# Moving one gamma multiply of a hidden-layer normalisation from VectorE to GpSimd

## What was changed

For n = 1, VectorE now runs `normalise_h` (the form that n = 0 uses) in place of `centre_h`; GpSimd runs `gamma_h` for n = 1 in the next step of its own loop, behind `feed_scale`; and `shift_h` on VectorE adds beta with a tensor_tensor and no longer multiplies by the reciprocal deviation. In `bias`, the wait before `hf[1]` is written again is on `z_done`.

```diff
                     if b > 0 and c % HCH == 0:
-                        dve.wait_ge(z_done[n] if n == 0 else gam_done[n], b)
+                        dve.wait_ge(z_done[n], b)
...
-                def centre_h(b, n):
-                    dve.wait_ge(h_mean[n], b + 1)
-                    if b == 0:
-                        dve.wait_ge(rows_in[1], 16)
-                    else:
-                        dve.wait_ge(hq_done[n], 2 * b)
-                    dve.scalar_tensor_tensor(hz[n][:, :], hf[n][:, :], neg_mean[n][:, 0:1], gam_bc[:, :], ALU.add, ALU.mult
-                                             ).then_inc(gam_done[n], 1)
-
                 def shift_h(b, n):
                     dve.wait_ge(gam_done[n], b + 1)
-                    dve.wait_ge(h_rstd[n], 2 * b + 2)
                     if b == 0:
                         dve.wait_ge(rows_in[2], 16)
-                    dve.scalar_tensor_tensor(hz[n][:, :], hz[n][:, :], hrstd[n][:, 0:1], bet_bc[:, :], ALU.mult, ALU.add
-                                             ).then_inc(bet_done[n], 1)
+                    dve.tensor_tensor(hz[n][:, :], hz[n][:, :], bet_bc[:, :], ALU.add).then_inc(bet_done[n], 1)
...
                     if live(i - 5):
-                        centre_h(i - 5, 1)
+                        normalise_h(i - 5, 1)
...
                     if live(i - 4):
                         feed_scale(i - 4)
+                    if live(i - 6):
+                        gamma_h(i - 6, 1)
                     if live(i - 5):
                         hidden_scale(i - 5, 0)
                         gamma_h(i - 5, 0)
```

## The computation

```python
def _L1_ffn_ref(x, w1, b1, gamma, beta, w2, b2):
    B, S, D, F = (4, 256, 256, 1024)
    ...
    h = bitlinear(x, w1, b1)            # 256 -> 1024
    h = jax.nn.gelu(h, approximate=False)
    h = layernorm(h, gamma, beta)       # (h - mu) * rsqrt(var + EPS) * gamma + beta
    return bitlinear(h, w2, b2)         # quantises h by its row maximum, 1024 -> 256
...
x = x + jnp.tanh(g_xattn[1]) * _L1_xattn_ref(_layernorm(x, axis=-1), ctx_2048, ...)
x = x + jnp.tanh(g_ffn[1]) * _L1_ffn_ref(_layernorm(x, axis=-1), ...)
```

## Where the time went without the edit

| what | value |
|---|---|
| time, median of 3 | 1526.48 us (1525.99 to 1530.7) |
| profiled execution: its time, its span | 1530.7 us, 1528.9 us |
| busy over the span: PE, DVE, ACT, POOL | 1369.9, 1001.0, 834.9, 482.8 us |
| busy from 1440 to 1460 us: PE, DVE, ACT, POOL | 14.42, 18.48, 16.28, 10.60 us |
| `shift_h`, L1714, on DVE: mean of 8 | 1278 ns |
| `hz` times gamma for n = 0, L1822, on POOL: mean of 8 | 2348 ns |

### One profiled run, no edit

One profiled execution on the slowest core, in us unless ns is written; L12 is line 12 of the kernel. 1 busy time (PEld: TensorE's weight loads), 2 busy tenths in 40 slices (PEclk: granted clock), 3 DMA queues, 4 the chain that ended last, 5 costly groups with the idle time before them and its releaser, 6 DMA issues. The chain is left out here.

```text
span 1528.9 us, 25814 instructions
## 1 busy us (share of the span) xinstructions
PE 1369.9 (90%) x9850; PEld 978.1 (64%) x9850; DVE 1001.0 (65%) x1781; ACT 834.9 (55%) x1168; POOL 482.8 (32%) x462
## 2 busy tenths in 40 slices
PE   3999999999999999999996569999899999767764
PEld 3747648467485574664843558888778888655542
DVE  4487685885966958759667544444445555568996
ACT  3494783955937739469385223334223333247886
POOL 1031121211321213022200325545435455425543
PEclk9999999999999999999998579999989999888886
DMA  7845908539268184491740554444424343200000
GB/s 216 277 164 178 323 12 293 209 96 333 79 209 298 36 296 177 139 330 39 247 167 1 173 152 108 108 108 108 109 72 108 96 120 85 70 1 1 14 14 28
DMA packets 113283, 213.88 MB, mean 140 GB/s; under 512 B 43736, under 2 KB 82656, under 8 KB 111136
## 3 DMA queue, kind: packets, MB, share of 16 engines
q1 hardware_dynamic: 112256, 209.92, 43.4%
q0 software_dynamic: 928, 2.62, 0.6%
HBM read 147.20 MB, written 65.31 MB: 139 GB/s over the span
## 5 line engine op out<-in xcount | busy, mean ns | idle before, releaser
L572 ACT ACTIVATE probs<-ps 128x1024 f32<-128x1024 f32 (+1 forms) x416 | 413.8, 1027 | 33.1 <-PE ps L464 33.1
L719 DVE TENSOR_SCALAR probs<-probs,prob_max 128x1024 f32<-128x1024 f32 (+1 forms) x416 | 335.9, 821 | 69.9 <-ACT probs L572 64.5
L479 PE MATMUL ps<-probs,vaug 128*32 128x256 f32 (+1 forms) x3328 | 264.2, 391 | 8.9 <-DVE probs L719 8.6
L1196 DVE TENSOR_TENSOR hu<-sg,wb 128x512 f32<-128x512 f32 x96 | 99.4, 1035 | 203.9 <-ACT sg L1069 195.3
L464 PEld LDWEIGHTS ps<-qstk,kstk 64*128 64x128 f32 (+1 forms) x1664 | 120.1, 180 | 165.2 <-ACT probs L572 116.1
L464 PE MATMUL ps<-qstk,kstk 64*128 64x256 f32 (+1 forms) x1664 | 205.4, 326 | 2.5 <-ACT probs L572 2.5
L1241 POOL TENSOR_TENSOR h_lo<-hw,h_hi 128x512 fp32r<-128x512 f32 x96 | 125.4, 1306 | 223.9 <-ACT h_hi L1071 223.9
L1071 ACT CAST h_hi<-hw 128x512 fp32r<-128x512 f32 x96 | 59.6, 621 | 199.9 <-DVE hw L1200 199.9
L540 ACT ACTIVATE ek<-ps 128x256 f32<-128x256 f32 (+1 forms) x104 | 39.8, 383 | 162.3 <-PE ps L384 162.3
L987 PE MATMUL ps<-whi_d,h_hi 128*128 128x256 f32 x392 | 112.2, 286 | 6.3 <-POOL h_lo L1241 6.3
L479 PEld LDWEIGHTS ps<-probs,vaug 128*32 128x32 f32 (+1 forms) x3328 | 66.3, 108 | 72.1 <-DVE probs L719 21.9
(11 more groups left out here) (232 smaller groups left out, 2792.6 us busy)
## 6 DMA issues: line engine op xcount, KB each, us to landing
kstk<-kparts SPq DMA_DIRECT2D x16, 3202.0 KB, 11.7
kparts<-kpart SPq DMA_DIRECT2D x64, 400.5 KB, 5.5
kparts<-kpart SPq DMA_DIRECT2D x64, 400.0 KB, 6.0
wb<-wT_rows SPq DMA_DIRECT2D x34, 384.0 KB, 5.0
ctxT_raw<-ctxT SPq DMA_DIRECT2D x16, 800.5 KB, 8.1
ctx<-ctx SPq DMA_DIRECT2D x8, 1536.0 KB
wb<-wT_rows SPq DMA_DIRECT2D x34, 256.0 KB, 4.7
qstk<-qparts SPq DMA_DIRECT2D x16, 512.0 KB, 5.1
```

Of the source, the lines that this page charges most:

```text
L479: mm = pe.matmul(ps[32 * j:32 * j + 32, c:c + S], vaug[0:n, t, h * VW:h * VW + 32], probs[0:n, u % PROBS, COL[j]:COL[j] + S], start=(t == ...
L572: act.activation(probs[0:n, u % PROBS, :], ps[0:n, c:c + 2 * BANK], ACT.Exp).then_inc(exp_done, 1)
L719: dve.tensor_scalar(probs[0:n, u % PROBS, :], probs[0:n, u % PROBS, :], PROB_MIN, w["prob_max"][0:n, c:c + 1], ALU.max, ALU.min).then_inc( ...
L1196: dve.tensor_tensor(hu[:, :], sg[:, s % 2, :], wb[p][:, s // 2, (s % 2) * BLK:(s % 2 + 1) * BLK], ALU.mult).then_inc(weighted, 1)
```

## On the chip

Slower: a run takes 0.69% more time than it did.

| kernel | time, us (median, lowest to highest) | ratio to before, 95% interval |
|---|---|---|
| before, with the runs made beside | 1527.6 (1525.99 to 1530.7) | |
| changed | 1538.42 (1537.5 to 1539.79) | 1.0069 [1.0049, 1.0089] |

The changed kernel is 10.8 us slower. Its profiled execution took 1537.55 us, with a span of 1535.6 us.

A forecast was written before the change was run, and what follows sets the result against it. The prediction took VectorE to bound the tail's step. Six steps at about 1.9 us (11.4 us), then about 1.1 and 0.4 us, were summed as some 12.5 us to 1539 us; it predicted 1538.5 us, range 1530 to 1542.

The forecast's parts named there:

- VectorE bounds the step of the tail: Tail: VectorE is busy 18.48 of 20 us, and the chain of waits runs down its queue.
- Normalising in place of centring, and GpSimd's reciprocal deviation earlier, give 0.44 us a step: Tail, VectorE: centring of 1.25 us becomes normalisation of 0.81; scale_y's reciprocal deviation also comes 0.44 us earlier.
- The multiply starts just as scale_y does, and goes first: Tail, GpSimd: the new multiply, right behind the reciprocal deviation, starts with scale_y, whose first instruction then stands still.
- The hold is as long as the multiply, 2.34 us: Start of scale_y: its first instruction stands still until the 2.34 us GpSimd multiply ends; the queue moves back too.
- The net of a step, forecast as 1.9 us: Tail steps where scale_y meets the multiply: 2.34 less 0.44, about 1.9 us lost in each of 6.
- The last two steps lose 1.1 and 0.4 us, because the shift waits for the multiply: End of tail: with no scale_y between, the shift waits, about 1.1 us more; the last step adds about 0.4.
- The sum, and so 1538.5 us: Whole kernel: some 12.5 us more, giving 1539 us; stated prediction 1538.5 us, slower with chance 0.80.
- The terms of the forecast, 11.4 and 1.1 and 0.4 us: Tail losses: 11.4 us over 6 steps with scale_y, about 1.1 in the next step, about 0.4 in the last.
- its largest term: Tail: 11.4 us lost over the 6 steps in which scale_y and the new multiply meet.
- The rival that scale_y isn't held: Tail: 6 steps gain 0.44 us each, the last two lose 1.5 us, about 1525.5 us; no separate chance given.
- The other rival, that scale_y goes first: Tail: only scale_y's last two instructions wait, some 0.75 us a step, 1532.5 us; no separate chance given.

The follow-up runs named there:

- the idle multiply: Kernel before plus one 128x1024 GpSimd multiply of gamma and beta into a tile nobody reads, behind feed_scale: 1540.62 us, ratio 1.0096.

## Review

### Why the prediction was right

**The cause is the new multiply on GpSimd, which keeps VectorE's next tensor_scalars from SBUF to SBUF standing until it ends.** In six steps of the tail the first two instructions of `scale_y` took 2.77 us in place of 0.74. With the multiply left out the kernel took 1523.44 us; with it, 1538.42. With a multiply of the same size added to the kernel before, on data that nobody reads, the kernel took 1540.62 us against 1527.13, and the pair took the same 2.77 us. With the multiply on half the columns the pair took 1.69 us and the kernel 1528.24. With those two instructions in the accumulating form, which ran in 0.54 us each beside the multiply, the changed kernel took 1528.53 us.

Point by point:

- *VectorE bounds the step of the tail.* Right in the main. The steps grew and shrank with VectorE's queue: five took 101.80 us before, 99.32 with VectorE's part of the change alone, 109.26 with the whole change. But TensorE has a part in it: the multiply on half the columns made the pair 0.95 us longer and a step 0.57 us longer than with no new multiply (102.16 against 99.32 us for five).
- *Normalising in place of centring, and GpSimd's reciprocal deviation earlier, give 0.44 us a step.* Right: from the statistics of `scale_y` (L1652) to its pair it was 3.24 us before (1446.56 to 1449.80) and 2.75 after (1447.66 to 1450.41), 0.49 us less. Part of it comes through GpSimd: its small tensor_scalar on the variance took 1.05 us before and 0.58 after, for it stood behind the centring and now stands behind the shorter normalisation; its row ends 0.08 us after theirs in both traces.
- *The multiply starts just as scale_y does, and goes first.* Right, in all six steps: 1450.35 against 1450.41 us in the one shown. Both stand behind the reciprocal deviation, whose row ends at 1450.38; why GpSimd comes first no run isolates.
- *The hold is as long as the multiply, 2.34 us.* The size was too high: the pair grew by 2.03 us. It ended 0.48 us behind the multiply, where alone it takes 0.74, and it had come 0.06 us after the multiply's start: 2.35 - 0.06 + 0.48 = 2.77. So some 0.26 us of the pair's own time no longer counts after a hold. The net of a step, forecast as 1.9 us, was 7.46 / 5 = 1.49, as 2.03 less 0.47 for the shorter normalisation and 0.06 for the shorter shift would have it. But the five steps grew by 1.85, 1.32, 1.96, 1.40 and 0.93 us, and the two largest are those in which TensorE's granted clock was 0.77 and not 0.84.
- *The last two steps lose 1.1 and 0.4 us, because the shift waits for the multiply.* Right in cause, about right in size. The shift's idle time is put down to the multiply twice, with 1.59 and 2.47 us. These are the rows that cut the stretch behind the eighth `scale_y`, before and changed:

```profile
1501.31 1.77 DVE L1706 SCALAR_TENSOR_TENSOR hz<-hf,neg_mean,t_gam 128x1024 f32<-128x1024 f32 x1
...
1513.21 1.79 DVE L1706 SCALAR_TENSOR_TENSOR hz<-hf,neg_mean,t_gam 128x1024 f32<-128x1024 f32 x1
```

```profile
1506.19 1.26 DVE L1697 TENSOR_SCALAR hz<-hf,neg_mean,hrstd 128x1024 f32<-128x1024 f32 x1
...
1519.19 1.26 DVE L1697 TENSOR_SCALAR hz<-hf,neg_mean,hrstd 128x1024 f32<-128x1024 f32 x1
```

Up to the first of them the stretch grew by 1.94 us (the pair is 2.01 us longer, the addition of beta in the shift 0.06 shorter), from the first to the second by 13.00 - 11.90 = 1.10, and from the second to the end by 13.84 - 13.12 = 0.72, together 3.76. The wait is not the only way to lose this: with a multiply that nobody waits for, the shift was held and took 2.53 and 3.26 us in place of 1.27 and 1.28.
- *The sum, and so 1538.5 us.* The terms of the forecast, 11.4 and 1.1 and 0.4 us, add up to 12.9; it rounded them to 12.5 and to 1539 us, and its last line took 1538.5, which is 12.0 above the 1526.48 us that it started from. Measured, the six steps gave 8.93 us in place of 11.4 (0.47 less in the step before the first hold, 7.46 more in the five steps, 1.94 more behind the eighth `scale_y`), and the last two steps 1.10 and 0.72, together 10.75 us. The medians differ by 10.8 us, with before at 1527.6 us in the comparison. So the mechanism was right and its largest term 2.5 us too high; that 1538.5 lies so near the measured 1538.42 is luck, for the start that was 1.1 us too low and the rounding made up for it.

The rival that scale_y isn't held (about 1525.5 us) is what the changed kernel comes near to where the pair takes a form that ran beside GpSimd: 1528.53 us. It stays 3 us above, and the small tensor_scalar behind the pair was held there for 0.4 us a step. The other rival, that scale_y goes first, never happened in six meetings.

The Trainium skill, page SBUF — State Buffer, section Who interferes with whom, states that VectorE in a 2-port mode and GpSimd share one pair of SBUF ports, which whoever issues first has for its whole instruction while the other is fully blocked, and it leaves the tensor_scalar that also writes its accumulator out of the forms that do this. The traces agree on both: 2.77 against 0.74 us for the pair, and 0.54 us an instruction in the accumulating form beside the same multiply. The same section has two inputs in SBUF contend with a GpSimd instruction that reads SBUF; the traces agree here too, for the feature map on VectorE (L1618, two inputs in SBUF) took 2.00 to 2.39 us behind the n = 0 multiply and 0.69 us where no multiply ran, before and after the change. That ports are what the two engines meet at is the page's account; the runs show the hold, its length and which forms it strikes.

### What to carry to other kernels

Work moved from VectorE to GpSimd can be paid twice, on GpSimd and again on VectorE, if VectorE's next instructions are tensor_scalars from SBUF to SBUF or have two inputs in SBUF: look at what VectorE runs in the window in which the moved instruction will run, not at how idle GpSimd is. Such a hold shows as a longer duration and not as idle time, so compare the longest and the shortest time of one instruction within a trace. And before a difference of two profiles is read, cut both at the same instruction and compare the stretches that the change doesn't touch: here they differed by 2.46 us the other way.

### What the runs showed of the hardware

- The hold went the other way as well: a GpSimd multiply of 128x1024, 2.34 to 2.37 us in the six steps, took 3.34 us (the idle multiply, L1837, from 1509.68 us) where it started 0.65 us behind a VectorE scalar_tensor_tensor with two inputs in SBUF (L1707, 1509.03 to 1510.80 us).
- A tensor_scalar of only 2 elements in each partition was held as well: 0.57 us in place of 0.17 beside the multiply. One of 1 element was not: the mean of n = 0 or 1 (L1691, 128x1) took 0.14 us at 1441.12 us in the trace of before, in the middle of GpSimd's beta addition (L1828, 1440.44 to 1442.80 us).
- The granted TensorE clock at the start of the tail was 0.83 over a window of 20 us in one execution and 1.00 in another, with the same instructions in that stretch; eight matmuls took 3.78 and 1.99 us. The two stretches at the start of the tail were together about 3.4 us longer in the first execution, a third of what the change cost; 2.46 of them stand in the rows of the matmuls.
